# Attention scores in four row groups, the maximum subtracted by GpSimd, and a new order of the steps

### What is the reference?

```python
# x (4, 1024, 256), ctx (4, 77, 256), 16 heads of 16; E = 48 experts, S = 4 slices, cap = 128
q, k, v = heads(layernorm(x) @ Wq), heads(ctx @ Wk), heads(ctx @ Wv)
s = q @ k.T / 4                      # (b, h, 1024, 77); masked, causal
x = x + tanh(g0) * (softmax(s) @ v) @ Wo
n = layernorm(x)
vals, idx = top_k((n @ Wr.T).T, 128) # per expert, over all 4096 tokens
w = softmax(vals)
h = gelu(n[idx] @ W1 + b1)           # per expert and slice
y = (h @ W2 + b2) * w
x = x + tanh(g1) * scatter_add(y, idx)
```

### What does the change do?

The scores of a tile become eight matmuls, each over 32 rows of the array (two heads) and 154 columns, the four row groups into four different PSUM banks; the block of keys has two heads' width and not eight. ScalarE copies all 16 heads' scores to SBUF, VectorE takes the maxima there, GpSimd subtracts them in place, and ScalarE takes one exponential over the 1,232 columns. GpSimd also applies the first norm. The statistics of the first norm are taken four tiles at a time, one step ahead of their use, and wait only for the inputs that they read. The value sums of a tile are divided as soon as they are there, in one place of VectorE's order and not in two. The last three steps have an order of their own, and all loops over steps are unrolled.

```diff
-BANKS = ((0, 4), (4, 10), (10, 16))
+ROWS = 32
+RG = P // ROWS
+HR = ROWS // DK
+WIDE = KC * HR * NK
+PV_AT, LG_AT = WIDE, 512 - P
...
+            def normalise(t, u, ln, i, to, done):
+                pool.tensor_scalar(to[:, u, :], xall[:, t, :], ln[1][:, i, 0:1], ln[3][:, i, 0:1], ALU.subtract,
+                                   ALU.mult).then_inc(s[done], 1)
...
+            def subtract_top(t):
+                v = t % 2
+                pool.wait_ge(s["top_done"], t + 1)
+                p = prob[:, v, :].rearrange("p (h k) -> p h k", h=H)
+                pool.tensor_tensor(p, top[:, v, :].rearrange("p (h a) -> p h a", a=1).broadcast_to([P, H, NK]), p,
+                                   ALU.subtract).then_inc(s["p_sub"], 1)
+            def step(k):
+                if there(k, GLAG):
+                    t = k - GLAG
+                    rstd(2 * t, t % 2, 1, ln2, "aggr2", t + 1, "var2", "var2")
+                    pool.wait_ge(s["var2"], 2 * t + 2)
+                    pool.tensor_scalar(ln2[3][:, t % 2, 1:2], ln2[1][:, t % 2, 0:1], ln2[3][:, t % 2, 0:1], -1.0, ALU.mult,
+                                       ALU.mult).then_inc(s["rstd2"], 1)
+                if there(k, SLAG):
+                    subtract_top(k - SLAG)
+                if there(k, 0):
+                    if k >= 2:
+                        pool.wait_ge(s["xT_ps"], k - 1)
+                    pool.wait_ge(s["rstd1"], k // SETS + 1)
+                    normalise(k, k % 2, ln1, k, xn, "xn_ready")
...
-            keys = kblk[:].rearrange("p (b c) (h k) -> p b c h k", c=KC, h=HH)
-            for h in range(HH):
+            keys = kblk.rearrange("p (b c) (h k) -> p b c h k", c=KC, h=HR)
+            link(dve.tensor_reduce(odd_even[:], head_of[:].rearrange("p (g h) -> p h g", h=HR), AX.X, ALU.add))
+            for h in range(HR):
                 link(dve.tensor_scalar(keys[:, :, 0, h, :], score_ps[:, 2, 0:B * NK].rearrange("p (b k) -> p b k", b=B),
-                                       head_of[:, h:h + 1], None, ALU.mult), True)
+                                       odd_even[:, h:h + 1], None, ALU.mult), True)
...
+            def statistics(g):
+                if g % 2 == 0:
+                    for i in range(2):
+                        dve.wait_ge(x_in[g + i], 16)
...
+            def tops(t):
+                v = t % 2
+                dve.wait_ge(s["s_out"], t + 1)
+                if t >= 2:
+                    dve.wait_ge(s["p_sub"], t - 1)
+                dve.tensor_reduce(top[:, v, :], prob[:, v, :].rearrange("p (h k) -> p h k", h=H), AX.X, ALU.min
+                                  ).then_inc(s["top_done"], 1)
+            def weighted(t):
+                v = t % 2
+                pv = pv_psum.rearrange("p c (h d) -> p c h d", d=DV)
+                inverse = den[:, v, :].rearrange("p (c h a) -> p c h a", c=KC, a=1)
+                dve.wait_ge(s["pv_ps"], KC * t + KC)
+                dve.reciprocal(inverse, pv[:, :, :, DK:DV]).then_inc(s["den_done"], 1)
...
+            def step(k):
+                q, at = k - PICK, (k - PICK) % LT
+                picking = k >= PICK
                 if there(k, SLAG):
+                    tops(k - SLAG)
                 if picking:
                     if at == 0:
                         load_logits(q // LT)
                     most_of(q, at, 0)
                     take_out(q, at, 0)
                     most_of(q, at, 1)
                     places_of(q, at, -1)
                     take_out(q, at, 1)
                     places_of(q, at, 0)
                     most_of(q, at, 2)
+                if there(k, DLAG):
+                    weighted(k - DLAG)
+                if picking:
                     places_of(q, at, 1)
                     take_out(q, at, 2)
+                if there(k, OLAG):
+                    first_sum(k - OLAG)
                 if picking:
                     most_of(q, at, 3)
                 if there(k, OLAG):
+                    second_stats(k - OLAG)
                 if picking:
                     places_of(q, at, 2)
                 if there(k, OLAG):
+                    second_aggr(k - OLAG)
                 if picking:
                     take_out(q, at, 3)
+            def last_step(k):
+                q, at = k - PICK, (k - PICK) % LT
+                most_of(q, at, 0)
+                places_of(q, at, -1)
+                take_out(q, at, 0)
+                order_some()
                 if there(k, OLAG):
+                    first_sum(k - OLAG)
+                most_of(q, at, 1)
...
+                if there(k, DLAG):
+                    weighted(k - DLAG)
+                take_out(q, at, 2)
...
+                if there(k, SLAG):
+                    t, v = k - SLAG, (u + SLAG) % 2
+                    act.wait_ge(s["s_ps"], t + 1)
+                    if t >= 2:
+                        act.wait_ge(s["pt_ps"], 3 * (t - 1))
+                    act.activation(prob[:, v, :].rearrange("p (c g x) -> p g c x", c=KC, g=RG), score_out, ACT.Copy
+                                   ).then_inc(s["s_out"], 1)
                 if there(k, TLAG):
                     turn_out(k - TLAG, (u + TLAG) % 2, "xT_ps", xt_ps, xT, "xT_sb")
+                if k >= NT + SLAG and there(k, OLAG):
+                    turn_out(k - OLAG, (u + OLAG) % 2, "oT_ps", ot_ps, oT, "oT_sb")
                 if there(k, DLAG):
                     probs_out(0)
                     probs_out(1)
                 if there(k, GLAG):
                     t, v = k - GLAG, (u + GLAG) % 2
+                    if t >= 2:
                         act.wait_ge(s["x2T_ps"], t - 1)
                         act.wait_ge(x2_stored[v], 8 * (t - v))
                     act.wait_ge(s["rstd2"], t + 1)
+                    act.activation(x2[:, v, :], xall[:, t, :], ACT.Identity, bias=ln2[3][:, v, 1:2],
+                                   scale=ln2[3][:, v, 0:1]).then_inc(s["x2_ready"], 1)
+                if k < NT + SLAG and there(k, OLAG):
+                    turn_out(k - OLAG, (u + OLAG) % 2, "oT_ps", ot_ps, oT, "oT_sb")
+                if there(k, DLAG):
+                    probs_out(2)
                 if there(k, GLAG):
                     turn_out(k - GLAG, (u + GLAG) % 2, "x2T_ps", xt_ps, x2T, "x2T_sb")
+                if there(k, TLAG):
+                    turn_out(k - TLAG, (u + TLAG) % 2, "q_ps", q_psum, qT, "q_sb", -DK ** -0.5)
                 if there(k, GLAG):
                     t, v = k - GLAG, (u + GLAG) % 2
                     act.wait_ge(s["lg_ps"], t + 1)
+                    if t >= 8:
                         act.wait_ge(s["loaded"], t // LT + 1)
                     j = t // 2 % 4
+                    act.activation(logit[G2 * v:G2 * v + E, j * P:j * P + P], lg_psum[G2 * v:G2 * v + E, :], ACT.Copy
                                    ).then_inc(s["lg_sb"], 1)
+                if there(k, SLAG):
+                    t, v = k - SLAG, (u + SLAG) % 2
+                    act.wait_ge(s["p_sub"], t + 1)
+                    act.activation(prob[:, v, :], prob[:, v, :], ACT.Exp).then_inc(s["p_exp"], 1)
...
+            def values(k, c):
+                t, v = k - DLAG, (k - DLAG) % 2
+                if c == 0:
+                    pe.wait_ge(s["pt_sb"], 3 * t + 2)
+                    if there(k, SLAG):
+                        pe.wait_ge(s["s_out"], k - SLAG + 1)
+                    if past(t, 1):
+                        pe.wait_ge(s["o_ready"], t)
+                for q in range(NCH):
+                    _, n, h0, nh = chunk(q)
+                    if c * NCH + q == GROUPS[2][0]:
+                        pe.wait_ge(s["pt_sb"], 3 * t + 3)
+                    mm = pe.matmul(pv_psum[:, c, h0 * DV:(h0 + nh) * DV], probT[0:n, v, c * NCH + q, :],
+                                   vblk[0:n, t // 8, c * NCH + q, 0:nh * DV], start=(q == 0), stop=(q == NCH - 1),
+                                   skip_group_check=True)
+                mm.then_inc(s["pv_ps"], 1)
             def step(k, u):
                 if there(k, SLAG):
                     t, v = k - SLAG, (u + SLAG) % 2
                     pe.wait_ge(s["q_sb"], t + 1)
+                    if t >= 1:
+                        pe.wait_ge(s["s_out"], t)
+                    if there(k, DLAG + 1):
+                        pe.wait_ge(s["o_ready"], k - DLAG)
+                    if there(k, GLAG + 1):
+                        pe.wait_ge(s["lg_sb"], k - GLAG)
+                    masked = t % 8 == 0
+                    for c in range(KC):
+                        for g in range(RG):
+                            mm = pe.matmul(score_out[:, g, c, :], qT[ROWS * g:ROWS * (g + 1), v, c, :],
+                                           kblk[ROWS * g:ROWS * (g + 1), t // 8 * KC + c, :], start=(c == 0),
+                                           stop=(not masked and c == KC - 1), skip_group_check=True)
+                    if masked:
+                        for g in range(RG):
```

(269 more changed lines are left out.)

133 lines of the change are left out of this document (38 added, 95 removed).

### Where does the old version spend its time?

The page is one execution under the profiler, slowest core; times in us unless marked ns, Lnnn a source line. Parts: engine busy times, 40 slices in busy tenths (PEclk is TensorE's granted clock), DMA queues, the critical chain, the costliest instruction groups (busy, mean ns, idle before and its releaser), DMA issues. The chain is left out here.

```text
span 682.4 us, 14911 instructions
## 1 busy us (share of the span) xinstructions
PE 577.8 (85%) x4510; PEld 503.4 (74%) x4510; DVE 391.3 (57%) x1284; ACT 303.4 (44%) x879; POOL 259.9 (38%) x440
## 2 busy tenths in 40 slices
PE   5789999999999999996100499999999898899992
PEld 3568888888888888884000499998888787799991
DVE  2747679999999999999999022222212212222221
ACT  0246666666666666662002044443333333334440
POOL 3255631111111111111210665565555556467531
PEclk9779999999999999996555599999999999999996
DMA  8990000200020002000741199999999899873322
GB/s 237 359 358 21 17 17 16 78 17 15 15 77 15 16 11 77 15 22 16 241 137 38 46 270 295 273 290 253 256 258 270 215 280 249 232 186 57 57 28 23
DMA packets 79704, 91.35 MB, mean 134 GB/s; under 512 B 8453, under 2 KB 53158, under 8 KB 79654
## 3 DMA queue, kind: packets, MB, share of 16 engines
q1 hardware_dynamic: 67455, 76.88, 34.2%
q0 software_dynamic: 10752, 12.64, 11.9%
q10 hardware_dynamic: 1447, 1.18, 0.8%
HBM read 75.21 MB, written 15.47 MB: 133 GB/s over the span
## 5 line engine op out<-in xcount | busy, mean ns | idle before, releaser
L966 ACT ACTIVATE probT<-score_ps,b1T 128x128 f32<-128x128 f32 x384 | 109.5, 368 | 186.0 <-PE score_ps L1172 186.0
L1172 PE MATMUL score_ps<-xT,w 128*128 128x128 f32 x1024 | 134.5, 286 | 0.5 <-DVE xT L824 0.5
L1172 PEld LDWEIGHTS score_ps<-xT,w 128*128 128x128 f32 x1024 | 128.1, 200 | 2.6 <-DVE xT L824 0.9
L841 DVE TENSOR_SCALAR x<-bank,meta 128x256 f32<-128x256 f32 x48 | 23.2, 483 | 169.9 <-DMA out_dram<-x,meta 147.0
L460 POOL DMA_INDIRECT out_dram<-x,meta x48 | 77.5, 1616 | 97.7 <-DVE x L841 73.4
L1061 PE MATMUL score_ps<-kblk,qT 128*128 (+3 forms) x256 | 80.0, 452 | 2.6 <-DVE prob L631 1.3
L387 POOL TENSOR_SCALAR ln_var<-ln_mv 128x1 f32<-128x1 f32 x64 | 14.1, 220 | 176.0 <-DVE ln_mv L682 146.7
L1107 PE MATMUL score_ps<-proj,probT 124*128 (+4 forms) x640 | 74.3, 273 | 0.0
L1107 PEld LDWEIGHTS score_ps<-proj,probT 124*128 124x128 f32 (+1 forms) x640 | 74.0, 192 | 0.1
L1061 PEld LDWEIGHTS score_ps<-kblk,qT 128*128 128x128 f32 x256 | 44.7, 197 | 26.6 <-issue 18.9
L442 POOL DMA_INDIRECT meta<-table,slot_of x48 | 47.3, 986 | 32.5 <-DMA table<-prob 18.1
(11 more groups left out here) (180 smaller groups left out, 981.9 us busy)
## 6 DMA issues: line engine op xcount, KB each, us to landing
w<-in_L_ffn_W_dram SPq DMA_DIRECT2D x160, 256.0 KB, 4.2
xall<-in_L_ffn_W_dram SPq DMA_DIRECT2D x60, 256.0 KB, 4.2
proj<-in_L_ffn_W_dram SPq DMA_DIRECT2D x20, 256.0 KB, 4.0
xall<-in_x_dram SPq DMA_DIRECT2D x8, 512.0 KB, 10.3
normed<-x SPq DMA_DIRECT2D x32, 128.0 KB, 1.7
out_dram<-xall SPq DMA_DIRECT2D x8, 512.0 KB, 3.4
table<-prob ACTq DMA_DIRECT2D x2, 384.0 KB, 4.9
meta<-table,slot_of POOLq DMA_INDIRECT x48, 3.9
```

What stands on the lines that cost most here:

```text
L966: act.activation(hT[:, e % 2, m, :], h_psum[e % 2][:, m, :], ACT.Gelu, bias=b1T[:].rearrange("p n c -> p (n c)")[:, NM * e + m:NM * e + m + 1]
L1172: mm = pe.matmul(h_psum[e % 2][:, m, :], w1[e % W][:, sl, k, c::2], xgT[:, e % 2, k, :], start=(k == 0), stop=(k == KC - 1))
```

### How fast was the old version?

| | us |
|---|---|
| time, median of 3 runs (lowest, highest) | 679.0 (676.87, 682.07) |
| the profiled execution: its time, its span | 684.21, 682.4 |
| TensorE busy in the span | 577.8 (85%) |
| VectorE busy | 391.3 (57%) |
| ScalarE busy | 303.4 (44%) |
| GpSimd busy | 259.9 (38%) |
| the 21 steps or so between 120 and 300 us | 180 |

### What did the forecast say?

VectorE and TensorE both fill the 8.57 us step, which falls to about 7.8: 23 us over some 30 steps, perhaps 3 from key block and start, 1 from the end; 679 less 27 is 652 us, range 637 to 672.

### What happened to the run time?

Faster: a run takes 2.4% less time than it did.

The changed kernel takes 663.1 us (median; 660.5 to 664.8), the kernel before 678.3 us: ratio 0.976, 95% interval 0.972 to 0.980. The profiled execution took 663.6 us with a span of 661.3 us.

The account below looks back on a forecast made before the run.

Parts of the forecast that it names:

- the forecast's first step: Pipeline of steps: VectorE and TensorE are both full at 8.57 us a step, so each gains only what both give up.
- The step, forecast 7.8: Attention pipeline: a step goes from 8.57 to about 7.8 us.
- TensorE's 0.7 us: Score matmuls in row groups: estimated saving per step, the middle between 0.2 us and, with overlapping loads, perhaps 1.1 us.
- VectorE's term: VectorE's step: subtraction and two reductions replaced by one reduction of about 1.45 us, saving roughly 1.1 us, to 7.5 us.
- the starting value: Step length before the change: 21 steps fill 180 us, 8.57 us each.
- The new chain on GpSimd: Copy, maxima, GpSimd's subtraction and exponential in a step: 6.4 us, 6.8 with hand-overs, fitting in 7.8 us.
- The way to a slower result: GpSimd's subtraction takes some 5 us, chain 9.3 us a step, kernel 700 us; slower by over 1% had chance 0.06.
- the same gain, 23 us: Whole pipeline: the step's shortening from 8.57 to about 7.8 us, counted over some 30 steps, gives 23 us.
- the two reasons given: Kernel start: the smaller key block and the shorter wait for input give perhaps 3 us together.
- The last steps' order: End of the pipeline: the new ordering there gives 1 us.
- the experts' stage: Stage after the attention pipeline: claimed not to change.

### Why was the prediction right, and where its terms were wrong?

The forecast was 652 us within 637 to 672, the measured time 663.1, from 678.3: right in direction and range, with 27 us of gain forecast and 15.2 found.

**The main cause.** The kernel got faster because a step of the attention pipeline became shorter on both engines that filled it: 7.86 us for 8.65 from tile 8 to tile 31, 18.2 us over 23 steps, at a granted clock of 1.00 in both. TensorE's part is the row groups, VectorE's is the subtraction that went to GpSimd, and neither does it alone. With everything changed but the scores over all 128 rows, a step took 9.17 us and the kernel 701.0; with everything changed but VectorE subtracting, 9.02 us and 693.4 (one run). Each is slower than the kernel before (677.4 beside them): the other parts of the change cost time that only both reliefs together pay back. The traces show where: in the first, TensorE waits 0.5 us a step for a copy that ScalarE makes behind the new copy of the scores (1.20 us); in the second, VectorE subtracts for all 16 heads and not for twelve (1.42 us for 1.10) and has lost two instructions that filled gaps (see below). No run took these parts out one by one. That each engine gains only what both give up, the forecast's first step, held.

**The step, forecast 7.8, measured 7.86, was right with two terms off, and that they cancelled was luck.** The forecast took 0.7 us off TensorE and 1.1 off VectorE, so TensorE, with 7.9 us, was to set the step and VectorE to have some 0.3 us over; it came out the other way round. TensorE's 0.7 us was the middle between 0.2 (sixteen loads at the value sums' pace of 0.115 us) and 1.1. The scores' matmuls took 0.81 us where they took 2.34 in the kernel before; their sixteen loads of 32 rows took 0.61 us, and the same sixteen over 128 rows 2.14: about 1.5 us saved either way, above the whole stated span. The mistake was to price loads that go to different row groups by the pace of loads that all need the whole array. A single load is hardly shorter (184 ns against 189), but sixteen of them took 0.61 us, so they overlap. The Trainium skill, TensorE: Matmul & The Clock Gate, Part 3: Packing small matmuls, says that loads and matmuls on different row groups overlap; the trace agrees.

VectorE's term was 7.5 us and came out at about 7.8, so VectorE is what now fills the step: between 120 and 280 us it waits 0.6 us in all for the scores, while TensorE waits 7.8 us for the turned input's copy. TensorE is close behind all the same, busy 58.23 of 60 us. With 1.5 us of loads put back on it the step grew by 1.3, and with 1.4 us of subtraction put on VectorE by 1.2, so neither had more than 0.2 to 0.3 us to spare. Of VectorE's missing 0.3 us, 0.1 is the starting value (8.57 us was 180 us over 21 steps; from tile to tile it is 8.65). The rest fits its own order. The timeline of VectorE in the changed kernel (start, length):

```profile
200.23 0.42 DVE L589 MAX8 m<-work 112x8 f32<-112x256 f32 x1
200.78 0.09 DVE L599 MATCH_VALUE_LOAD work<-m,work 112x8 f32 x1
200.86 0.41 DVE L599 MATCH_REPLACE8 work<-m,work 112x256 f32<-112x256 f32 x1
201.37 0.43 DVE L589 MAX8 m<-work 112x8 f32<-112x256 f32 x1
201.72 0.07 DVE L610 MATCH_VALUE_LOAD i<-m,work 112x8 f32 x1
201.78 0.42 DVE L610 FIND_INDEX8 i<-m,work 112x8 uint32<-112x256 f32 x1
202.28 0.09 DVE L599 MATCH_VALUE_LOAD work<-m,work 112x8 f32 x1
```

Independent neighbours overlap by about 0.08 us (201.37 + 0.43 = 201.80, the next starts at 201.72). An instruction that needs the one before it starts about 0.12 us after its end (200.65 to 200.78). In the kernel before, the second reduction and the subtraction stood between such pairs; with them gone there are two more exposed pairs in a step, some 0.2 us each, which is more than enough for what is missing. That is read from the timelines, no run isolated it.

**The new chain on GpSimd did not bind.** The subtraction was put at 2.5 us and took 2.25; with the copy (1.20), the maxima (1.43) and the exponential (1.22) the chain is 6.1 us without hand-overs. ScalarE, whose exponential ends it, waited 0.2 us in all before 20 of them. The way to a slower result, GpSimd at half the rate or held up beside VectorE, did not come: the subtraction took 2,247 to 2,252 ns in all 32 tiles, and the maxima 1,426 in the mean for 1,232 columns, in line with 1,102 for 924. The Trainium skill, SBUF — State Buffer, Who interferes with whom, says that VectorE's tensor_reduce never contends with GpSimd on trn2. This trace hardly tests it: the subtraction starts when the maxima are done, and only short instructions of GpSimd run beside them. What VectorE runs beside the subtraction is the picking, and its MAX8 took 419 ns in the mean, 420 in the kernel before.

**The early steps were the error in the sum.** The forecast gave all of some 30 steps the same gain, 23 us; from tile 0 to tile 31 the two traces differ by 12.0 us. From tile 2 to tile 7 the changed kernel took 47.6 us, 5.4 more than before, where five steps at 7.8 us are 39. GpSimd's queue is served in order, and the batched statistics of the first norm, needed steps later, stood ahead of the second norm's result that ScalarE waited for. With the batch moved behind it on GpSimd alone, the stretch took 39.2 us and the kernel 656.2: that one order cost about 7 us, most of the 11 us by which the forecast was too low.

**The start gave 6.5 us, not 3, and one of the two reasons given did nothing.** Of the 6.5 us, 1.7 are no gain of the change: the same eight matmuls of the keys ran slower in the one profiled execution of the kernel before (4.03 us at a granted clock of 0.73, against 2.34 in the others). In neither trace was VectorE idle right before its first statistics, so the wait for fewer inputs saved nothing. The smaller key block did save: it took VectorE 0.98 us and not 3.66. And the first tile's scores with their mask, not counted in the forecast, took about 2.6 us and not 5.5. With the scores over all 128 rows and the wide key block put back, the start took 40.0 us again, for 34.0. The last steps' order was put at 1 us; from tile 31 to the experts' first gather the two kernels differ by 0.1 us.

**The rest is the experts' stage**, forecast unchanged. Its length varied from 289 to 296 us over six traces of kernels with the same code there; the pipeline's 18.5 us of gain, or 16.8 without the 1.7 us above, and the medians' 15.2 differ by less than that. Whether the change itself costs a microsecond or two there stays open.

### What carries over to other kernels?

When two engines fill a step, price both and test both: here either relief alone was a loss against the old kernel, and the two together a gain. Small contractions put on different row groups can cost much less than the same matmuls over the whole array, loads included: here 0.61 us of loads for 2.14. A sum that comes out right can hide two terms that are off; compare each engine's own term with the trace. When a batch of early work is moved ahead, look at what stands behind it in each in-order queue, and not only at whether the engine has room: GpSimd was half idle in the early steps and still cost 7 us by its order.

### What did the hardware show that was not expected?

Sixteen weight loads of 32 rows x 128 columns followed each other 0.038 us apart, against 0.134 us for 128 rows, though each is listed with nearly the same length (184 and 189 ns). On GpSimd the first norm, a TENSOR_SCALAR with two per-partition operands over 256 columns, took 1,231 ns, 4.8 ns a column, while the TENSOR_TENSOR over 1,232 columns took 2,249 ns, 1.8 ns a column: the operation that reads one large tensor was dearer per column than the one that reads one and broadcasts another. It does two operations a column and not one, which may be part of it; no run varied either.
